# New planned times for the merged engine programs of two phases of an eight-layer network

**Trace summary.** The page is one execution under the profiler, slowest core; times in us unless marked ns, Lnnn a source line. Parts: engine busy times, 40 slices in busy tenths (PEclk is TensorE's granted clock), DMA queues, the critical chain, the costliest instruction groups (busy, mean ns, idle before and its releaser), DMA issues. The chain is left out here.

```text
span 3534.7 us, 48772 instructions
## 1 busy us (share of the span) xinstructions
PE 2656.4 (75%) x15734; PEld 1828.7 (52%) x15734; DVE 1981.3 (56%) x5951; ACT 1355.4 (38%) x3442; POOL 1179.3 (33%) x1199
## 2 busy tenths in 40 slices
PE   2788788887888878888788887876399955545940
PEld 2455555554555655555555554544288833335930
DVE  4465655656555565565655656542355546655649
ACT  1234343343433434344343343432155533332522
POOL 3122222322223232232222323211144425664756
PEclk8689898898888989889898898877599978777975
DMA  3000010000000001000010000000222145524336
GB/s 102 13 13 20 17 35 15 24 20 20 32 10 29 20 17 35 10 29 20 17 35 10 29 17 17 20 6 6 84 59 59 55 127 165 174 66 130 102 101 178
DMA packets 198372, 171.21 MB, mean 48 GB/s; under 512 B 21496, under 2 KB 163787, under 8 KB 197484
## 3 DMA queue, kind: packets, MB, share of 16 engines
q1 hardware_dynamic: 180973, 134.38, 12.8%
q0 software_dynamic: 17152, 33.73, 2.8%
HBM read 115.84 MB, written 53.75 MB: 48 GB/s over the span
## 5 line engine op out<-in xcount | busy, mean ns | idle before, releaser
L1947 POOL DMA_INDIRECT moe_back<-work x280 | 275.9, 985 | 282.2 <-DVE work L2043 201.6
L484 POOL TENSOR_TENSOR rstd<-var,minus_half 128x4 f32<-128x4 f32 x96 | 103.1, 1074 | 336.3 <-DVE var L462 336.0
L1416 ACT ACTIVATE work<-PS,sm 128x128 f32<-128x128 f32 (+3 forms) x256 | 131.5, 527 | 196.9 <-DVE sm L1468 196.9
L1981 PE MATMUL PS<-experts,work 128*128 x544 | 181.7, 457 | 0.0
L1037 ACT ACTIVATE work<-PS,e_b 128x512 f32<-128x512 f32 x128 | 86.2, 686 | 178.7 <-PE PS L1017 178.7
L1467 DVE TENSOR_REDUCE sm<-PS 128x2 f32<-128x256 f32 (+3 forms) x128 | 105.0, 820 | 83.8 <-PE PS L1350 83.8
L2058 DVE SCALAR_TENSOR_TENSOR work<-work,PS 128x341 f32<-128x341 f32 x136 | 69.5, 511 | 144.1 <-ACT work L2050 144.1
L1016 PE MATMUL PS<-xT,e_w 128*128 128x512 f32 x192 | 141.9, 830 | 9.0 <-ACT work L1037 9.0
L917 POOL TENSOR_TENSOR work<-work 128x509 f32<-128x509 f32 (+2 forms) x48 | 69.5, 1447 | 227.2 <-ACT work L749 224.7
L1286 POOL DMA_INDIRECT moe_in<-sent,sent_to x128 | 131.9, 1030 | 39.0 <-issue 25.3
L2148 ACT ACTIVATE work<-PS,e_b 128x128 f32<-128x128 f32 x288 | 90.4, 364 | 134.4 <-PE PS L2121 129.2
(11 more groups left out here) (471 smaller groups left out, 7492.2 us busy)
## 6 DMA issues: line engine op xcount, KB each, us to landing
adjT<-in_adj_t_dram SPq DMA_DIRECT2D x24, 1024.0 KB, 5.1
work<-moe_in SPq DMA_DIRECT2D x280, 64.5 KB, 1.8
adjT<-in_adj_dram SPq DMA_DIRECT2D x16, 1024.0 KB
work<-moe_back SPq DMA_DIRECT2D x64, 256.0 KB
experts<-in_adj_t_dram SPq DMA_DIRECT2D x8, 1024.0 KB
moe_back<-work POOLq DMA_INDIRECT x280, 2.3
carry_x<-x SPq DMA_DIRECT2D x16, 256.0 KB
carry_x<-experts SPq DMA_DIRECT2D x16, 256.0 KB
```

What stands on the lines that cost most here:

```text
L484: nc.gpsimd.tensor_tensor(rstd[u][:], var[u][:], minus_half[:], ALU.pow).then_inc(S[f"rstd{u}"], 1)
L1416: ins = nc.scalar.activation(work[u][:, 7 + h, 0:w], PS[u][:, h, 0:w], ACT.Exp, scale=HDA ** -0.5, bias=sm[u][:, 1 + t, h:h + 1], accum_ou ...
L1947: nc.gpsimd.indirect_dma_start(out=moe_back, out_offset=bass.IndirectOffsetOnAxis(ap=rows_in_at(j)[:, P:ROW].bitcast(I32), axis=0), in_=ro ...
L1981: mm = nc.tensor.matmul(PS[j % 2][:, 1 + b, 0:hidden], chan_at(j), w(expert[j]), start=True, stop=True)
```

**Starting point.**

| what | value |
|---|---|
| profiled execution | 3536.94 us, span 3534.7 us |
| second phase | starts at 2869.98 us of the span (first load), one graph each 17.07 us |
| 3010 to 3120 us, busy of 110 us | DVE 75.75, POOL 70.70, PE 65.08, ACT 43.35 |
| DMA share in the same stretch | 0.50 |
| last phase, 3440 to 3535 us, busy of 95 us | DVE 86.03, POOL 59.60, ACT 24.73 |

**Task.**

```python
# the phase called second below: the sixth layer's mixture is added, then the seventh layer
x = x + (weight0 * got0 + weight1 * got1)        # rows that two experts returned
x0 = _layernorm(x)
h = layer_norm(x0, ln_gamma, ln_beta)
agg = einsum('bij,bjh->bih', adj, h)
x = x + x0 + relu(agg @ W_rel + b_rel + h @ W_root)
x0 = _layernorm(x)                               # input of the eighth layer
gate_logits = x0 @ gate_w + gate_b               # 16 experts
topk_vals, topk_idx = top_k(gate_logits, 2)
# ... x0's rows are scattered to the places of their two experts

# the phase called last below
y = x0 + topk_w[0] * got0 + topk_w[1] * got1
x = x + (y - mean(y)) / sqrt(var(y) + eps) * gamma + beta
```

**Change tried.** The two tables of planned times and their distances between graphs are replaced. Instructions, tiles, semaphores, DMA programs of SyncE and the number of lanes stay; only the order of steps inside each engine's program can differ.

```diff
         SECOND = {
-            "tensor": [313, 317, 424, 610, 633, 712],
-            "scalar": [255, 298, 320, 385, 546, 625, 704],
-            "vector": [0, 279, 298, 339, 445, 591, 686, 738, 743],
-            "gpsimd": [268, 472, 764, 836, 957, 992],
+            "tensor": [1010, 1015, 1059, 1174, 1174, 1245],
+            "scalar": [0, 27, 67, 67, 194, 194, 226],
+            "vector": [537, 547, 614, 702, 797, 826, 843, 880, 970],
+            "gpsimd": [695, 983, 1140, 1140, 1176, 1296],
         }
-        SECOND_APART = 204
+        SECOND_APART = 150
...
         LAST = {
-            "scalar": [98],
-            "vector": [0, 96, 150],
-            "gpsimd": [23, 44, 114],
+            "scalar": [886],
+            "vector": [519, 588, 644],
+            "gpsimd": [0, 5, 98],
         }
-        LAST_APART = 52
+        LAST_APART = 55
```

**Predicted.** The prediction took a loop between graphs, not a full engine, to bound the second phase: 8 us from the steady loop plus 12 to 15 at the start, 20 to 23 in sum, 3530 to about 3509 us, range 3498 to 3523.

**After the run.** The edit saved 0.8% of the run time.

The kernel after takes 3504.2 us (median of 5, 3502.96 to 3511.58) beside 3532.45 us for the kernel before on the same chip: a ratio of 0.992, interval 0.9899 to 0.994, or 28 us less. In the profiled executions the second phase, from its first load to the first instruction of the next phase (L1832), shrank by 29.2 us, from 323.9 to 294.7 us. The part ahead of it, which no kernel here changes, took anything from 2856.8 to 2870.1 us in the seven profiled executions, so a few microseconds between two launch times say little and the length of the phase says more; each length is from one execution. The last phase takes 115.7 us (first load at 3385.24 us, span 3500.9 us) beside 115.5 us, and every engine's instructions stand there in the order they had.

A forecast was written before the change was run, and what follows sets the result against it.

The forecast's parts named there:

- The last phase: Last phase: the new tables, once sorted, give each engine the order it had; no change there.
- The old loop: Second phase before the change: a serial loop through all engines, no graph overlapping another, sets 17.07 us a graph.
- The new loop: Second phase: places, fill, six scatters, root, normalise, h, new x; 16.4 us, 0.7 less for some 12 graphs, 8 us.
- Start of the phase: Second phase, first three or four graphs: 12 to 15 us apart instead of 17; with earlier first h, 12 to 15 us gained.
- the sum: Whole kernel: the forecast gains added up, 20 to 23 us, taking 3530 to about 3509 us.
- The step that failed: End of the second phase: the drain keeps the same chain and the same ten last scatters.
- The feared outcome: Second phase: new waits among VectorE, ScalarE, TensorE or for landings add 2 us a period; over 18 us, 3545 us; slower 0.04.

**Why the prediction was right, and where it missed.**

The forecast was 3509 us, 3498 to 3523; measured 3504.2 us.

The words used here: new x is a graph's result in the second phase (VectorE, L1704). The first and the second root are GpSimd's reciprocal roots for the two norms of a graph (L1752, L1756). The places are the row numbers to which a graph's rows are scattered. A fill (GpSimd, L1283) writes the column of numbers that is sent along, and waits until earlier scatters of the same rows have landed in memory. The drain is what is left of the phase behind the last new x.

1. The old loop: right, with one of its two links unnamed. It was said that the second root of a graph stood ahead of the first root of the next, so that new x, two roots, normalise, h, adjacency product and output product ran in series, 17.07 us a graph. Of two kernels with the new tables and the fourth scatter step moved up, the one with the old order of the roots and of new x took 3565.9 us, with 19.3 us a graph, and the one without it 3507.2 us. The roots were named as what closed that loop, but VectorE's order (new x ahead of the next graph's shift) closes it too: with the two roots of the kernel before exchanged alone, the period stayed at 17.07 us and the kernel took 3530.5 us beside 3536.9.

2. The new loop: right, and to a tenth of a microsecond. The sum of places, one fill, six scatters, root, normalise, h and new x gave 16.4 us; measured 16.34 us over 11 graphs. Two of its terms were off and nearly cancel: fill and scatters took 7.9 us (2986.99 to 2994.90) and not 7.7, places and hand-overs 1.1 and not 1.4. With eight scatters in that loop and all else alike it was 18.75 us a graph, and the kernel took 3534.2 us beside 3535.0 before the change; with four it was 14.0 to 14.8 us once the loads were over.

3. Start of the phase: right in kind. 12 to 15 us were forecast for an earlier first h and quicker first graphs; it was 9.9 us (3.6 and 6.4). Graphs 12 to 15 us apart were there twice (13.0 and 13.8 us); the third distance was 18.0 us, as a fill waited 4.4 us for a landing. Another 4.7 us, which the sum did not have, came at the last graph, whose new x has no root and h of a next graph ahead of it.

4. The step that failed: "The drain is the same chain and the same ten last scatters." This put the gain behind the last new x at nothing; it was 6.5 us (38.4 to 31.9). With the 4.7 us at the last graph that is 11 us more than the sum had, and the start of the phase brought 2 to 5 us less: the total (20 to 23 us forecast, 28 us measured) came out as near as it did partly by luck. The sum counted only the scatters behind the last places, and neither those of earlier graphs behind the last second root (20 before, 18 after) nor the wait of a fill for the scatters just ahead of it, 1.5 us each time. With only the old order of the scatter steps put back it was 38.0 us again; as the last new x came 1.2 us sooner there, 4.9 us of the 11.2 us gained from the fifteenth new x to the end of the phase are due to that order, with three waits of 1.5 us in the trace. What made the rest of the 11.2 us was not separated by a run.

5. The last phase: right. Sorted, its new times give the old order on each engine, and it takes 115.7 us beside 115.5.

6. The feared outcome, a new wait of 2 us a graph from the new order on ScalarE and TensorE or from landings, did not come in the steady part; a landing wait held up one early graph by 1.7 us (18.0 beside 16.3 us, point 3). It was close: in the periods with loads a landing wait of 1.3 to 2.0 us at the fill between first and second root fell into time in which GpSimd had nothing else to do. With the fourth scatter step moved up, so that two scatters fewer stood in the loop, the same wait grew to 3.4 to 4.7 us and came onto the path: 7.2 us more from the fourth to the fifteenth new x.

The main cause of the 28 us: the new order takes the adjacency product and the output product, 8.8 us from h to new x, out of the loop between graphs. With the old order of the roots and of new x put back in the new tables (and the fourth scatter step moved up), the distance between graphs was 19.3 us and not 16.3, and the phase 352.6 us and not 294.7. What replaces the products in the loop are six scatters, 7.9 us with their fill, which makes only 0.73 us a graph, 8.0 us in all. The larger part of the phase's gain (21 of 29 us) comes at its two ends: 3.6 us up to the first new x, 6.4 us at the next three graphs, where few scatters stand in the loop yet, 4.7 us at the last graph, and 6.5 us behind it. Of the last two, 4.9 us are the new order of the scatter steps, in which fills no longer stand directly behind the scatters that they wait for. The 3.6 us are another cause: VectorE no longer combines the second graph ahead of the first one's shift. That is read from the traces (the first normalising starts 1.9 us behind the first root, before 6.4) and was not changed alone.

**What to carry to other kernels.**

When no engine is full and the period is steady, look for the loop: follow one graph's chain from an instruction to the same instruction of the next graph, and ask which orders on which engines close it. One engine's order may not be enough to open it: with GpSimd's two roots exchanged alone, the period stayed at 17.07 us. Count then what the new order puts into the loop, and count the ends of the phase by themselves, all leftover work and every wait for a landing included: with 16 graphs they were worth more than the steady part.

**What the runs showed of the hardware.**

The time of the same eight matmuls depends on the granted clock under them. The adjacency product took 3.60 us where the granted clock was 1.00 throughout (in the kernel with two scatters fewer in the loop), 4.61 us in the kernel before, 5.33 us with the roots exchanged alone, and 6.11 us with the serial loop put back. The stretches of these products, in the columns of the busy times above (the kernel with two scatters fewer in the loop; before; roots alone; serial loop back):

```profile
2964.90:2968.50 3.60, 3.60 (x10) 1.36 (x8) 2.59 (x17) 0.00 (x0) 2.72 (x3) 1.00 0.39 114
```

```profile
3010.20:3015.80 5.60, 5.60 (x15) 3.07 (x16) 5.33 (x26) 2.43 (x7) 4.11 (x6) 0.74 0.21 66
```

```profile
3020.07:3026.30 6.23, 6.23 (x14) 3.15 (x15) 5.92 (x30) 2.36 (x6) 4.06 (x6) 0.65 0.28 81
```

```profile
3097.00:3103.10 6.10, 6.10 (x11) 2.52 (x11) 4.69 (x25) 1.65 (x4) 4.72 (x6) 0.59 0.47 133
```

A clock of 0.50 is 1.2 GHz, 1.00 is 2.4 GHz. In the last three TensorE had stood idle for 2.7 to 3.4 us ahead of the transpose in front of the product, and the clock was 0.50 at the product's start. It rose about 2 us into the product in the kernel before (0.50 up to 3013.00, 0.86 in the next half microsecond), 3.5 us into it with the roots exchanged (1.00 from 3024.50), and 5 us into it with the serial loop put back (0.98 from 3102.00). Each product took 3.60 us plus half of the time up to the rise: 4.6, 5.35 and 6.1 us, beside the measured 4.61, 5.33 and 6.11. By the Trainium skill (page "TensorE: Matmul & The Clock Gate", section "What's actually happening") the half clock is the default and activity releases it; the rows agree. What it means here: in a serial loop a microsecond saved elsewhere moves the product relative to the rise of the clock and can be lost there, as the 0.72 us with the roots exchanged. In the steady part of the new order the product took anything from 4.60 to 6.04 us and the period stayed at 16.34 us, since it is off the loop.

A scatter that is reported with 0.96 us takes 1.26 us from start to start. The Trainium skill (page "Perfetto Trace Analysis", section "GPSIMD Engine Instruction") advises just this, to time GpSimd by the spacing of starts; the loop of 16.34 us only adds up so.

A fill directly behind its scatters started 2.4 us after the last of them was issued when no loads ran (kernel before, 3168.61 to 3171.03). While loads ran it started 6.0 us after it (two scatters fewer in the loop, 3027.62 to 3033.64). The Trainium skill (page "DMA: Bandwidth & Descriptors", section "Anatomy of one DMA — SWDGE (gpsimd) path") gives about 2 us as the fixed cost of such a DMA, near the quiet case. That the loads make the difference was seen beside them in time and not isolated by a run.
